# Late loads on ScalarE's queue, one relay fewer, context loads early, a shorter rounding and new orders in a two-layer decoder on eight cores

**Profiler page.** The page is one execution under the profiler, slowest core; times in us unless marked ns, Lnnn a source line. Parts: engine busy times, 40 slices in busy tenths (PEclk is TensorE's granted clock), DMA queues, the critical chain, the costliest instruction groups (busy, mean ns, idle before and its releaser), DMA issues.

```text
span 214.4 us, 3857 instructions; the slowest of 8 cores (208.6 to 214.4 us)
## 1 busy us (share of the span) xinstructions
PE 193.9 (90%) x1454; PEld 123.2 (57%) x1454; DVE 113.4 (53%) x239; ACT 89.3 (42%) x181; POOL 66.9 (31%) x63
## 2 busy tenths in 40 slices
PE   7869999999639999999999999999979998986874
PEld 2546664677137665576688778647555555543442
DVE  2422236979403977338455633767514147799900
ACT  3412221436503426573575755443355865511110
POOL 3200499172920642964857000000000000037400
PEclk9975888999966999999999999999999999999558
DMA  7999999502991029100000000000000000000000
GB/s 141 272 348 326 333 325 358 216 0 50 120 195 32 3 59 125 15 0 5 3 0 0 3 0 0 5 0 0 5 0 3 0 0 3 0 3 0 0 21 21
DMA packets 5713, 16.03 MB, mean 75 GB/s; under 512 B 640, under 2 KB 4288, under 8 KB 5056
## 3 DMA queue, kind: packets, MB, share of 16 engines
q1 hardware_dynamic: 5552, 15.52, 28.5%
q10 hardware_dynamic: 144, 0.27, 0.4%
HBM read 12.41 MB, written 0.23 MB: 59 GB/s over the span
## 4 chain that ended last, share of the span: by engine, by line
PE 73%; DVE 11%; DMA 5%; issue 4%; ACT 3%; POOL 1%; SPq 1%; ACTq 0%; DVEq 0%
PE PS L315 7%; PE PS L413 6%; PE PS L306 5%; PE PS L437 5%; DMA pk_xaux<-xaux 5%; PE PS L681 4%; PE PS L389 4%; PE PS L616 4%; PE PS L519 3%; PE PS L530 3%; DVE negmax L1319 2%; PE PS L500 2%; PE PS L569 2%; PE PS L465 2%; PE PS L483 2%
## 5 line engine op out<-in xcount | busy, mean ns | idle before, releaser
L961 ACT ACTIVATE PT<-PS 125x896 f32<-125x896 f32 (+1 forms) x32 | 28.8, 916 | 19.8 <-PE PS L437 7.0
L1319 DVE TENSOR_REDUCE negmax<-PS 112x4 f32<-112x448 f32 (+1 forms) x16 | 18.0, 1165 | 18.6 <-PE PS L389 18.5
L269 POOL TENSOR_TENSOR K<-K,V 112x352 f32<-112x352 f32 x3 | 2.7, 889 | 68.5 <-DVE V L1414 68.5
L1664 POOL TENSOR_TENSOR pk_xown<-pk_xown 128x704 f32<-128x704 f32 x6 | 10.0, 1673 | 26.6 <-DVE pk_xown L1442 26.6
L437 PE MATMUL PS<-PT,V 125*32 125x112 f32 (+1 forms) x512 | 16.1, 263 | 0.4 <-ACT PT L961 0.4
L437 PEld LDWEIGHTS PS<-PT,V 125*32 125x32 f32 (+1 forms) x512 | 11.6, 109 | 7.0 <-issue 4.9
L413 PE MATMUL PS<-Q,K 64*125 64x448 f32 (+1 forms) x64 | 14.6, 536 | 0.0
L681 PE MATMUL PS<-pk_down,d_lowA 128*112 128x256 f32 (+1 forms) x24 | 10.6, 595 | 3.0 <-ACT d_lowA L1080 1.7
L315 PE MATMUL PS<-pk_xaux,pk_ctx 128*125 128x256 f32 x24 | 10.2, 579 | 1.6 <-DMA pk_xaux<-xaux 1.6
L656 PE MATMUL PS<-pk_up,xnT 128*112 128x352 f32 x32 | 9.9, 463 | 1.4 <-ACT xnT L912 1.4
L1248 DVE TENSOR_TENSOR X<-PS,X 112x256 f32<-112x256 f32 x8 | 3.4, 423 | 14.5 <-PE PS L681 7.9
(11 more groups left out here) (207 smaller groups left out, 402.3 us busy)
## 6 DMA issues: line engine op xcount, KB each, us to landing
pk_up<-up SPq DMA_DIRECT2D x1, 2164.0 KB, 19.3
pk_down<-down SPq DMA_DIRECT2D x1, 2144.0 KB, 25.3
pk_fp<-fp SPq DMA_DIRECT2D x1, 2112.0 KB, 34.6
pk_down<-pk_down SPq DMA_DIRECT2D x16, 128.0 KB, 4.4
pk_xown<-xown SPq DMA_DIRECT2D x1, 1282.0 KB, 12.9
pk_up<-f_g SPq DMA_DIRECT2D x8, 128.5 KB, 5.6
pk_rope<-rope SPq DMA_DIRECT2D x1, 1024.0 KB, 29.0
pk_cross<-cross SPq DMA_DIRECT2D x1, 768.0 KB, 27.0
```

Source lines behind the costliest of these rows:

```text
L961: act.activation(PT[0:n, slot], PS[0:n, bk.at(name):bk.at(name) + NS, 0:R * T], ACT.Exp).then_inc(*bk.read(name))
L1319: last = v.tensor_reduce(negmax[:, b, :, at:at + 3:2], PS[0:T, bank:bank + 4, lo:hi], AX.X, ALU.max, negate=True)
L1664: gp.tensor_tensor(xr, xr, magic, ALU.add).then_inc(s("m_rounded"), 1)
```

**Starting point.**

| what | value |
|---|---|
| time, median of 3 runs | 214.66 us (214.16 to 215.03) |
| the profiled execution: time / span of its slowest core | 216.16 / 214.4 us |
| spans of the eight cores | 208.6 to 214.4 us, mean granted TensorE clock 0.921 to 0.959 |
| PE busy | 193.9 us (90% of the span) |
| DVE, ACT, POOL busy | 113.4, 89.3, 66.9 us |
| PE busy, 44 to 60 us / 60 to 80 us | 12.91 of 16 / 17.00 of 20 us |
| granted TensorE clock at 10 to 16 / 16 to 24 us | 0.75 / 0.55 |
| granted clock at 80 to 190 us | 1.00, PE busy 106.2 of 110 us |
| PE busy and clock at 190 to 200 / 200 to 215 us | 7.13 of 10 at 0.86 / 10.15 of 15 at 0.61 |
| DVE busy at 190 to 200 us | 9.42 of 10 us |
| data moved by the DMA engines | 16.03 MB |

**Computes.**

```python
# layer 0
x += attention_64(norm(x))                    # one causal head of width 64
x += [ (1-g)*selfattn(norm(x)) + g*crossattn(norm(x), ctx) ] @ Wo + bo   # 16 heads of 16, separate softmaxes, g per head
h  = gelu(butterfly(norm(x) @ W_exp + b_exp, up_weights) + up_bias)      # 1024 wide, 10 butterfly stages
x += butterfly(h, down_weights) @ W_con + b_con + down_bias
# layer 1
x += causal_attention_with_rope(norm(x))      # 16 heads of 16
x += crossattn with rms-normed q and k (norm(x), ctx)
x += fp4_linear(silu(fp4_linear(norm(x), w_gate)) * fp4_linear(norm(x), w_up), w_down)   # 704 wide

def fp4_quant_dequant(x):                     # blocks of 16 along the last dim; activations and weights
    scale = max(max(abs(xb)) / 6, 1e-12)
    xn = xb / scale
    return nearest(xn, [0, .5, 1, 1.5, 2, 3, 4, 6]) * scale
```

**Change tried.** The loads of cross, rope and fp4 leave SyncE's queue and are issued by ScalarE after the second normalisation. The context loads come ahead of attn, split into b = 0 and b = 1, and xaux is split into keys and values. The down factor is written straight into d_wcon, without the relay d_back: the relays f_moved and d_moved are left. The bias of the up factor is summed by GpSimd and VectorE along a path table (f_path) in place of eight matmuls; f_high is re-indexed, so that a copy writes f_up through a permuted view. The rounding to fp4 takes |x| times a constant on ScalarE (Abs), then a maximum with the constant that is fused into the add and the subtract on VectorE; the weights' pieces keep their own maximum and stay on GpSimd for the rest. All hidden pieces are now rounded on VectorE. The orders of all engines and many banks are new. In the cut below a line "..." also stands where removed lines of the old order are left out; they are to be read in the listing above.

```diff
-NQX = 9
-EXPONENT = 0x7F800000
-ROUND = 0.75 * 2.0 ** 23
+NQX = 7
+ROUND = 2.0 ** 22 + 4.0
...
-    "xaux": (("x_wka", KD * D), ("x_wva", KD * D), ("x_bka", KD), ("x_bva", D), ("x_g", H)),
+    "xaux": (("x_wka", KD * D), ("x_bka", KD), ("x_wva", KD * D), ("x_bva", D), ("x_g", H)),
...
-    "up": (("f_low", NLOW + 24), ("f_wexp", NHT * (D + 1)), ("f_high", HIGH * NHT * NHT), ("f_upb", NHT), ("same", 16)),
+    "up": (("f_low", NLOW + 24), ("f_wexp", NHT * (D + 1)), ("f_high", HIGH * NHT * NHT), ("f_upb", NHT), ("same", 16), ("f_path", HIGH * NHT * NHT)),
...
-                pe.wait_ge(s("ld_ctx"), 16)
-                pe.wait_ge(s("ld_xaux" if st == "x" else "ld_cross"), 16)
+                pe.wait_ge(s("ld_ctx%d" % b), 16)
+                pe.wait_ge(s("ld_xkeys" if st == "x" else "ld_cross"), 16)
...
-            def unfold_bias(bank):
-                pe.wait_ge(s("f_block"), 3)
-                pe.wait_ge(s("f_moved"), 16 * NHT)
-                take("f_hb", bank)
-                for t in range(NHT):
-                    last = pe.matmul(PS[:, bank, t:t + 1], f_block[:, t * 128:(t + 1) * 128], f_wexp[:, t, D:D + 1], start=True, stop=True)
-                last.then_inc(*bk.full("f_hb"))
...
-                pe.wait_ge(s("d_back"), 16 * NHT)
+                for j in range(2 * half, 2 * half + 2):
+                    pe.wait_ge(*bk.done(f"f_down{j}"))
...
             a_project(0, 0)
...
+            a_values(0, 1)
+            context_values("x", x_wva, 0, 0, 2)
             a_scores(0, 0)
...
+            turn_tokens("a", 0, 1, 3)
+            context_keys("x", x_wka, 0, 1, 4)
+            a_turn(0, 5)
+            a_values(1, 0)
             a_weighted(0, 1)
...
+            context_keys("x", x_wka, 1, 0, 4)
+            a_output(0, 5)
+            context_values("x", x_wva, 1, 1, 1)
+            context_values("x", x_wva, 1, 2, 0)
             context_keys("x", x_wka, 0, 0, 1)
...
+            turn_tokens("x", 1, 0, 0)
+            a_project(1, 5)
+            x_values(0, 4)
+            a_scores(1, 5)
             x_project(0, "q", 0)
...
+            x_project(0, "k", 4)
+            a_turn(1, 5)
+            context_values("x", x_wva, 0, 2, 1)
             x_scores(0, 0, 0, 2)
...
+            a_weighted(1, 1)
+            context_keys("x", x_wka, 1, 1, 0)
+            a_output(1, 1)
+            context_values("x", x_wva, 0, 1, 6)
             x_scores(0, 0, 1, 2)
...
+            fold_up(0, 0)
+            fold_up(1, 6)
+            fold_up(3, 0)
+            x_scores(0, 1, 0, 4)
+            unfold_down(3, 0)
             turn_tokens("x", 1, 1, 1)
...
+            fold_up(2, 2)
             x_values(1, 1)
...
+            x_project(1, "k", 2)
+            x_project(1, "q", 1)
+            x_scores(0, 1, 1, 2)
+            unfold_down(0, 0)
+            unfold_down(2, 1)
+            context_values("x", x_wva, 1, 0, 0)
+            x_scores(1, 1, 1, 2)
+            unfold_up(0, 1, 1)
+            unfold_up(1, 1, 0)
+            turn_maxima("x", 0, 1)
+            unfold_up(1, 0, 6)
+            x_scores(1, 0, 0, 2)
+            unfold_down(1, 1)
...
+            turn_sums("c", 1, 6)
+            m_turn(0, 7)
+            m_product(0, 1, 6)
+            m_product(0, 0, 4)
+            m_turn(1, 6)
+            m_product(1, 0, 6)
             m_product(1, 1, 4)
...
+            m_turn_hidden(0, 1, 6)
+            m_turn_hidden(0, 0, 7)
+            m_down(0, 0, 7)
             m_down(0, 1, 0)
...
+            m_turn_hidden(1, 0, 6)
             m_turn_hidden(1, 1, 4)
+            m_down(1, 0, 5)
             m_down(1, 1, 0)
...
             def unfold_up_out(k, half):
                 name = f"f_up{k}{half}"
-                copy(name, f_up[:, k, half * 512:(half + 1) * 512], PS[:, bk.at(name), :])
+                act.wait_ge(s("f_paths"), 3)
+                dst = f_up[:, k].rearrange("p (t i u) -> p u t i", t=NHT, u=8)[:, 4 * half:4 * half + 4]
+                copy(name, dst, PS[:, bk.at(name), :].rearrange("p (u t i) -> p u t i", u=4, t=NHT))
 
             def unfold_down_out(j):
                 name = f"d_h{j}"
@@ -987,11 +970,11 @@
 
             def fold_down_out(j):
                 name = f"f_down{j}"
-                copy(name, d_part[:, 2 * j:2 * j + 2, :], PS[:, bk.at(name), :].rearrange("p (t d) -> p t d", t=2))
+                copy(name, d_wcon[:, 2 * j:2 * j + 2, :], PS[:, bk.at(name), :].rearrange("p (t d) -> p t d", t=2))
...
+            def m_magnitudes(c):
+                act.wait_ge(s("m_xr"), c + 1)
+                act.activation(m_magic, m_xr, ACT.Abs, scale=ROUND).then_inc(s("m_abs"), 1)
+
+            def m_token_magnitudes(b):
+                act.wait_ge(s(f"m_tokens{b}"), NQX - 3)
+                act.activation(h_magic[b][:, 0:D], h_xr[b][:, 0:D], ACT.Abs, scale=ROUND).then_inc(s(f"m_tokens{b}_abs"), 1)
+
+            def m_hidden_magnitudes(b, h):
+                part = slice(h * FH, (h + 1) * FH)
+                act.wait_ge(s(f"m_hidden{b}{h}"), NQX - 3)
+                act.activation(h_magic[b][:, part], h_xr[b][:, part], ACT.Abs, scale=ROUND).then_inc(s(f"m_hidden{b}{h}_abs"), 1)
...
+            def late_loads():
+
+                for name in ("cross", "rope", "fp4"):
+                    act.dma_start(pack[name][:], a[name]).then_inc(s("ld_" + name), 16)
...
             deviation(0, 0)
+            a_bias()
             deviation(0, 1)
...
             turned_in("a", 0)
             a_heads(0)
+            gate_exponentials()
             turned_in("a", 1)
             a_exponentials(0)
+            context_keys(0, 1)
+            a_weighted(0)
+            context_keys(1, 0)
+            deviation(1, 0)
+            late_loads()
...
+                v.wait_ge(s("f_paths"), 3)
+                v.tensor_reduce(f_hb[:], f_path[:, 1], AX.X, ALU.add).then_inc(s("f_sums"), 1)
+                v.wait_ge(s("f_sums"), 1)
+                v.tensor_tensor(f_hb[:], f_hb[:], col["f_upb"], ALU.add).then_inc(s("f_hb"), 1)
...
-                    lambda: v.scalar_tensor_tensor(out=xr, in0=src, scalar=BELOW, in1=bcast(rs, 2, BLK), op0=ALU.mult, op1=ALU.mult),
-                    lambda: v.tensor_scalar(magic.bitcast(I32), xr.bitcast(I32), EXPONENT, None, ALU.bitwise_and),
-                    lambda: v.tensor_scalar(magic, magic, 1.0, ROUND, ALU.max, ALU.mult))
+                    lambda: v.scalar_tensor_tensor(out=xr, in0=src, scalar=BELOW, in1=bcast(rs, 2, BLK), op0=ALU.mult, op1=ALU.mult))
                 for n, step in enumerate(steps):
                     if n:
                         v.wait_ge(s(sem), n)
                     step().then_inc(s(sem), 1)
+
+            def rounded(sem, done, dst, sc, xr, magic):
+
+                v.wait_ge(s(sem + "_abs"), 1)
+                v.scalar_tensor_tensor(out=xr, in0=magic, scalar=ROUND, in1=xr, op0=ALU.max, op1=ALU.add).then_inc(s(sem), 1)
+                v.wait_ge(s(sem), done + 1)
+                v.scalar_tensor_tensor(out=xr, in0=magic, scalar=ROUND, in1=xr, op0=ALU.max, op1=ALU.subtract).then_inc(s(sem), 1)
+                v.wait_ge(s(sem), done + 2)
+                v.scalar_tensor_tensor(out=dst, in0=xr, scalar=-1.0, in1=bcast(sc, 2, BLK), op0=ALU.mult, op1=ALU.mult).then_inc(s(sem), 1)
...
-                v.wait_ge(s("m_xr"), c + 1)
-                v.tensor_scalar(m_magic.bitcast(I32), m_xr.bitcast(I32), EXPONENT, None, ALU.bitwise_and).then_inc(s("m_powers"), 1)
-                v.wait_ge(s("m_powers"), 2 * c + 1)
-                v.tensor_scalar(m_magic, m_magic, 1.0, ROUND, ALU.max, ALU.mult).then_inc(s("m_powers"), 1)
+                v.wait_ge(s("m_abs"), c + 1)
+                v.tensor_scalar(m_magic, m_magic, ROUND, None, ALU.max).then_inc(s("m_powers"), 1)
...
             m_tokens(0)
+            m_tokens_rounded(0)
             quotients("c", 1)
             norm_sums(5, 1, (s("c_added1"), 1))
             norm(5, 1)
             m_tokens(1)
+            m_hidden(0, 1)
+            m_tokens_rounded(1)
+            m_rounded(0, 1)
             m_hidden(0, 0)
-            m_hidden(0, 1)
             m_hidden(1, 0)
+            m_rounded(0, 0)
             m_hidden(1, 1)
+            m_rounded(1, 0)
             m_rounded(1, 1)
             add("m_o0", 0)
...
+            def bias_paths(part):
+
+                sem = s("f_paths")
+                if part == 0:
+                    gp.wait_ge(s("ld_up"), 16)
+                    gp.tensor_tensor(f_path[:, 0], f_path[:, 0], f_path[:, 1], ALU.mult).then_inc(sem, 1)
+                    gp.wait_ge(sem, 1)
+                    gp.tensor_tensor(f_path[:, 0], f_path[:, 0], f_path[:, 2], ALU.mult).then_inc(sem, 1)
+                else:
+                    for j in range(4):
+                        gp.wait_ge(*bk.done(f"f_g{j}"))
+                    gp.wait_ge(sem, 2)
+                    gp.tensor_tensor(f_path[:, 1], f_path[:, 0], bcast(f_g0[:, :, D], 1, NHT), ALU.mult).then_inc(sem, 1)
...
-            high_blocks("f", f_high, f_block, 0)
```

(248 more changed lines are left out.)

387 lines of the change are left out of this document (114 added, 273 removed).

**Effect.** New time over old: 1.018, so slower.

The changed kernel takes 218.25 us (median of 4 runs, 217.16 to 218.88) against 214.41 us before (4 runs): a ratio of 1.018, 95% interval 1.012 to 1.024. It is slower, where a gain of 6 us was forecast.

What follows compares the result with a forecast made beforehand. TensorE was taken to bound the kernel almost everywhere between 13 and 180 us. The sum was 214.7 - 2 - 3 - 1 - 1 + 1 = 208.7 us, range 204.5 to 213.

Steps and rivals of the forecast that it cites:

- a saving of 7 us: Whole kernel: 2 us at the front, 3 before the up factor, 1 from dropped relay and bias matmuls, 1 at the end.
- waits between engines: Some of the gain at the start of the kernel was to return as engines waiting for each other, 1 us.
- The rival: Late loads beside up and down delay GpSimd; up factor's block holds TensorE over 5.63 us, ScalarE stalls; 217 us, slower 0.09.
- The hole before the up factor: TensorE's 5.63 us wait before the up factor: earlier last fold, about 8 us of work behind it, 3 us back.
- The lost relay and the eight bias products: Down factor's dropped relay d_back and the up bias's eight dropped matmuls: about 1 us gained together.
- The front: TensorE's first wait, for xaux until 12.80 us: two or three projections move into it, 2 us gained.
- VectorE's part: Final hidden-piece rounding: 0.34 us a piece saved, another operation to ScalarE, three from GpSimd added at 0.52 each; about cancels.
- The part behind it: TensorE's turns and down products after VectorE's final rounding, 3.48 us for the last half: perhaps 1 us saved.

**Why the prediction was wrong.**

The prediction was 208.7 us (204.5 to 213), from a saving of 7 us and 1 us given back as waits between engines. The measured time is 218.25 us, 1.8% slower than before. The step that failed is that 1 us: it stood for no wait that had been looked up. One wait alone, of GpSimd for a bias load, cost 4 us or more.

**The main cause is a wait that the sum did not hold.** The change puts the sum of the two down biases ahead of the down factor's blocks on GpSimd, and at the same time lets ScalarE issue 3.9 MB of late loads from its own queue at 19 to 20 us. On the slowest core the bias load, last in SyncE's queue, then lands at 38.55 us and not at 31.4. GpSimd stands for 6.84 us, TensorE waits 6.19 us for the down factor's block (2.1 to 6.2 us over the eight cores), its clock is 0.50 at 40 to 44 us, and the last fold of the up factor, behind the block's product in TensorE's order, starts the up factor's relay late. Three edits, each on another part of this chain, remove it: with only the sum of the biases put back on GpSimd the kernel took 215.0 us (ratio 0.999), with only the late loads put back on SyncE's queue 214.0 us (0.992), with only the last fold moved ahead of the block's product 213.7 us (0.992). Two of them together give no more than one (0.991 with the sum and the loads put back, 1.000 with the sum put back and the fold moved), so it is one wait and not several. By these runs it cost 1.9 to 2.6%, 4 to 5.5 us, each good to about 0.7 of a point: the whole loss, and perhaps more.

**The queue.** All loads together end about when they did: fp4 lands at 43.9 us against 42.4. What changed is who gets the rate meanwhile. The DMA engines are full in both kernels (share 0.92 to 1.07, 304 to 363 GB/s in stretches of 4 us from 8 to 36 us). The load down lands 3.3 us later and the small bias load 7 us later: it now ends behind cross (33.8 us) and rope (38.2 us), which in the kernel before landed after it. The Trainium skill, page "DMA: Bandwidth & Descriptors", section "Issuing engines are not separate DMA queues", says that transfers started by different engines run on the same 16 DMA engines and interleave; the trace agrees, with the bias load at 38.55 us beside the late loads and at 32.6 us with them put back on SyncE's queue.

**The rival named the wrong block.** The prediction's way to the other side, at 217 us, had the late loads beside up and down, a late GpSimd chain and the up factor's block holding TensorE. The first half happened, the block was the other one: the up factor's block was ready at 50.16 us and held nothing, and its products began 4.4 us earlier than before (58.09 against 62.54); the down factor's first product came at 42.04 us with 6.19 us of waiting. Its 217 us came close by another way than it named. It had 9% of the chances. What was left out was to ask what each call moved forward in GpSimd's order waits for; only the transfers beside up and down were thought of. The diff showed it: a sum that needs the last load of the queue now stood ahead of blocks that need an earlier one.

**The hole before the up factor.** Forecast: 3 us of 5.63 come back. Measured: 1.7 us (3.95 left), since the last fold came at 44.28 us rather than 49.00, but the relay needs 5.22 us to issue and about 5 us more to land, with some 8 us of work behind it. With the sum of the biases put back the fold comes at 40.46 us and the relay starts at 42.30, but the hole grows to 4.93, as issuing it then takes 7.17 us. So an earlier fold alone doesn't close the hole: it is set by the relay, issue and landing, against the work behind it.

**The lost relay and the eight bias products.** Forecast: 1 us of gain. No run prices it alone. The relay that is left for the down factor became a wait of its own, 2.59 us (1.7 to 2.6 us over the cores), which the kernel before had on no core: its eight DMAs are issued from 66.61 to 72.29 us, and TensorE has run out of other work at 73.57.

**The front was sized too small.** Forecast: 2 us, from projections that move into the wait for xaux. On core 2 TensorE reached its third block of scores at 34.76 us against 38.83, with about 1 us more of other work done, so 5 us. Core 2 had the best front of the eight: the medians are 36.0 and 38.8 us, so some 4 us. Core 2's idle time up to there hardly changed, and six cores still wait for xaux. What changed is the clock: at 12 to 24 us it was 0.62, 0.50 and 0.60 on core 2 before and is 1.00 after (0.75 to 1.00 over the cores, against 0.50 to 0.72), and eight context products took 3.64 us before and take 2.00 now:

```profile
17.25 2.00 PE L304 MATMUL PS<-pk_xaux,pk_ctx 128*125 128x256 f32 x8
```

**The end.** That VectorE's part about cancels was right: 19.4 us from the last normalisation to its last rounding before, 19.6 after, though it now rounds all four hidden pieces. The part behind it, sized at 1 us, gave 3.0 us on core 2 (11.0 against 8.0), but that is the clock of one core: it was 0.66 there before, while five of the other cores had 1.00 and took 7.2 to 7.5 us. The medians of the eight cores are 7.4 us before and 6.4 after, which is the 1 us of the forecast. The last operations of VectorE and TensorE on core 2 after:

```profile
208.58 0.53 DVE L1440 SCALAR_TENSOR_TENSOR V<-K,t_sc 112x352 f32<-112x352 f32 x1
...
211.28 3.00 PE L663 MATMUL PS<-pk_down,d_lowA 128*112 128x256 f32 x12 [0.24 <-ACT d_lowA L1072]
```

**What stays open.** Even without the wait the kernel is at best 0.8 to 0.9% faster than before (0.992, 0.991), where the front and the end together gain some 5 us by the medians of the cores. Against that stand the new wait for the down relay (2.6 us) and 1.7 us more between the first normalisation of layer 1 and the last. Both are seen in the traces; neither was undone by a run. A second cost is that of the queue. With the sum of the biases put back and the late loads on ScalarE's queue the kernel is at 0.999, with the late loads put back as well at 0.991. In the first SyncE takes 6.4 to 8.5 us over the cores to issue the up factor's relay, in the second 5.1 to 5.2, and TensorE's hole before the up factor is longer by about 1.2 us (medians). Why issuing takes longer is not shown, and it is not all: with the last fold alone moved ahead it takes 6.6 to 10.0 us, and that kernel is still at 0.992. That ScalarE's part in the rounding of the weights is at fault was tried: with the magnitudes taken on VectorE the kernel took 219.5 us, no less than the changed kernel.

**What to carry to other kernels.**

An engine with a fixed order and little to do can hold the busiest one: for each call that moves forward in such an order, write down the last load it waits for and when that load lands, and compare it with what now stands behind it. When the DMA engines are full, a load put on a second queue takes from the first one's rate, and here the small load at the tail of the first queue slipped most. When the engine that bounds the kernel must wait for a block, put the work that starts a long relay ahead of that wait, not behind it.

**What the runs showed of the hardware.**

A hole of TensorE cost more than its length here. After the 6.19 us of waiting four products with the down factor's block took 2.08 us and the four of the last fold 1.87 us; without the hole, with the sum of the biases put back, the same took 1.13 and 1.05 us. So about 1.8 us came on top, at a granted clock of 0.50 in the stretch from 40 to 44 us. The clock can also stay low without a hole: on core 6 before, TensorE was busy throughout 12 to 24 us at 0.50. What brings it back there was not tried.

In the changed kernel SyncE needs 0.59 to 0.69 us to issue each of the relay's DMAs of 128 KB, 5.2 us for eight, as long as one of them then takes to land (5.1 us). It can be longer. Where the relay starts at 38.8 to 42.5 us while loads that ScalarE issued are in flight, single issues take up to 3.1 us and the eight 6.4 to 10.0 us (24 cores of three kernels: the sum of the biases put back, the last fold ahead, and both). With the same loads in flight on SyncE's own queue the eight take 5.1 to 5.2 us on all 16 cores of two kernels. In the kernel before they took 5.9 to 6.4 us with no load in flight, so the loads are not the only thing that stretches them.
